# A decoder layer on one core: another order of the last turns on VectorE, GpSimd and ScalarE

### What is the reference?

```python
x = _layernorm(x + _L0_attn_ref(x, ...))        # 16 heads of 16, decayed scores, keys and values through a latent of 64
x = _layernorm(x + _L0_xattn_ref(x, ctx, ctx, mask, ...))   # one head of 64 over 361 context positions
x = _layernorm(x + _L0_ffn_ref(x, ...))         # mixture of experts

def _L0_ffn_ref(x, Wg, bg, W1, b1, W2, b2):     # 16 experts, 256 -> 1024 -> 256
    xf = x.reshape(-1, d)                       # 3200 tokens
    cap = -(-n_tok // n_exp)                    # 200 slots for each expert
    score = jax.nn.softmax(xf @ Wg + bg, axis=-1)
    gate, idx = jnp.max(score, axis=-1), jnp.argmax(score, axis=-1)
    onehot = jax.nn.one_hot(idx, n_exp, dtype=jnp.int32)
    pos = jnp.sum((jnp.cumsum(onehot, axis=0) - 1) * onehot, axis=-1)
    keep = pos < cap
    safe_pos = jnp.where(keep, pos, cap - 1)
    buf = jnp.zeros((n_exp, cap, d), x.dtype).at[idx, safe_pos].add(jnp.where(keep[:, None], xf, 0.0))
    h = jax.nn.relu(jnp.einsum('ecd,edh->ech', buf, W1) + b1[:, None, :])
    y = jnp.einsum('ech,ehd->ecd', h, W2) + b2[:, None, :]
    out = y[idx, safe_pos] * gate[:, None]
    return jnp.where(keep[:, None], out, 0.0).reshape(x.shape)
```

### What was edited?

It is made only for u of 16 and more, the turns behind the loops (`draining`). On VectorE the slots are written ahead of the tokens, and the gates right behind the tokens. On GpSimd the dispatch of the second batch of a pair stands right behind that of the first. On ScalarE the row of batch 2u-10 and its third normalisation stand behind the two copies of cross query and cross output; in the turn 20 that normalisation stands behind both rows.

```diff
+        def draining(u):
+
+            return isinstance(u, int) and u >= B // 2
...
             def body(u):
                 b, p = functools.partial(Batch, u), functools.partial(Pair, u)
-                put_row(b(-10))
+                if not draining(u):
+                    put_row(b(-10))
                 put_turned(b(-4), 1)
                 put_cross_query(b(-6), M0)
-                normalise_third(b(-10))
+                if not draining(u):
+                    normalise_third(b(-10))
                 put_cross(b(-7), M1)
+                if draining(u):
+                    put_row(b(-10))
+                if draining(u) and u < B // 2 + 4:
+                    normalise_third(b(-10))
                 exponents(b(-4), 3)
                 normalise_second(b(-8))
...
                 put_row(b(-9))
+                if draining(u) and u == B // 2 + 4:
+                    normalise_third(b(-10))
                 put_turned_cross(b(-6), M2)
                 normalise_first(b(-5))
                 normalise_third(b(-9))
...
                 slot_bases(p(-5))
+                if draining(u):
+                    put_slots(p(-5))
                 put_tokens(p(-5))
+                if draining(u):
+                    put_gates(p(-5))
                 put_logits(b(-8), M1)
                 first_residual(b(-4), M2)
-                put_gates(p(-5))
+                if not draining(u):
+                    put_gates(p(-5))
                 cross_sums(b(-6))
                 stats(1, b(-4))
                 maxima(b(-2), 0)
                 masked_scores(b(-5), M1)
                 maxima(b(-2), 1)
-                put_slots(p(-5))
+                if not draining(u):
+                    put_slots(p(-5))
                 cross_maxima(b(-5))
...
                 scale_and_shift(1, b(-2))
                 dispatch(b(-8))
+                if draining(u):
+                    dispatch(b(-7))
                 subtract(b(0), 2)
                 scale_and_shift(2, b(-4))
                 subtract(b(0), 3)
-                dispatch(b(-7))
+                if not draining(u):
+                    dispatch(b(-7))
                 scale_and_shift(3, b(-5))
```

### What did one profiled run look like?

The page is one execution under the profiler, slowest core; times in us unless marked ns, Lnnn a source line. Parts: engine busy times, 40 slices in busy tenths (PEclk is TensorE's granted clock), DMA queues, the critical chain, the costliest instruction groups (busy, mean ns, idle before and its releaser), DMA issues. The chain is left out here.

```text
span 614.2 us, 19913 instructions
## 1 busy us (share of the span) xinstructions
PE 560.1 (91%) x5736; PEld 506.0 (82%) x5736; DVE 457.8 (75%) x2111; ACT 378.0 (62%) x993; POOL 328.4 (53%) x560
## 2 busy tenths in 40 slices
PE   4589999999999999999999999519999999999992
PEld 3478888888888888888888787318999999999991
DVE  3267888988988988898898986414787687687782
ACT  1147778877887887887887887414635545545530
POOL 2134465766766765766676675430345535536534
PEclk9679999999999999999999999658999999999996
DMA  7865666656547547556555634522586877877820
GB/s 206 225 175 139 194 193 201 166 148 185 158 133 194 163 134 201 157 138 183 161 143 166 180 94 163 173 76 87 181 267 212 270 253 203 279 241 222 278 70 22
DMA packets 90392, 108.03 MB, mean 176 GB/s; under 512 B 14110, under 2 KB 78419, under 8 KB 90350
## 3 DMA queue, kind: packets, MB, share of 16 engines
q1 hardware_dynamic: 82832, 99.32, 55.2%
q0 software_dynamic: 4096, 5.81, 3.2%
q10 hardware_dynamic: 3422, 2.39, 1.5%
HBM read 81.97 MB, written 26.32 MB: 176 GB/s over the span
## 5 line engine op out<-in xcount | busy, mean ns | idle before, releaser
L1526 POOL TENSOR_TENSOR space<-space,mx 100x400 f32<-100x400 f32 x128 | 108.6, 855 | 86.3 <-DVE mx L1155 85.6
L1155 DVE CUSTOM_DVE_ANT_0 space<-bank,cst 100x100 f32<-100x100 f32 x512 | 102.2, 256 | 10.6 <-issue 5.6
L810 PE MATMUL bank<-bxT,w 128*128 128x200 f32 x512 | 92.0, 339 | 2.1 <-ACT bxT L845 2.1
L810 PEld LDWEIGHTS bank<-bxT,w 128*128 128x128 f32 x512 | 88.7, 194 | 2.6 <-ACT bxT L845 2.6
L832 PE MATMUL bank<-w2h,hh 128*100 128x256 f32 x256 | 72.8, 285 | 0.2 <-issue 0.2
L888 ACT ACTIVATE space<-space 100x400 f32<-100x400 f32 x128 | 68.6, 537 | 7.1 <-POOL space L1526 6.9
L832 PE MATMUL bank<-w2h,hl 128*100 128x256 f32 x256 | 71.8, 281 | 0.0
L832 PE MATMUL bank<-w2l,hh 128*100 128x256 f32 x256 | 71.8, 280 | 0.0
L845 ACT ACTIVATE pT<-bank 100x400 f32<-100x400 f32 x128 | 64.4, 504 | 6.0 <-PE bank L608 5.7
L594 PE MATMUL bank<-cst,space 100*100 100x100 f32 x512 | 65.7, 251 | 0.7 <-ACT space L888 0.7
L1509 POOL TENSOR_TENSOR rs<-ve,half 100x1 f32<-100x1 f32 x96 | 53.8, 561 | 11.6 <-ACT x L912 4.3
(11 more groups left out here) (148 smaller groups left out, 1496.4 us busy)
## 6 DMA issues: line engine op xcount, KB each, us to landing
w<-in_w SPq DMA_DIRECT2D x32, 1024.0 KB, 8.1
cT<-in_ctxT SPq DMA_DIRECT2D x32, 361.0 KB, 3.8
keys_d<-khl SPq DMA_DIRECT2D x64, 100.0 KB, 2.5
kM<-keys_d SPq DMA_DIRECT2D x64, 100.0 KB, 2.8
queries_d<-qhl SPq DMA_DIRECT2D x60, 100.0 KB
qS<-queries_d SPq DMA_DIRECT2D x30, 200.0 KB, 3.0
slots<-empty SPq DMA_DIRECT2D x5, 650.0 KB, 4.5
space<-slots SPq DMA_DIRECT2D x16, 203.1 KB
```

The source lines that it names most:

```text
L810: i = mm(psH[q][:, (j % 2) * CAP:(j % 2 + 1) * CAP], w1[:, r, c, j * P:(j + 1) * P], bxT[:, r, c, :], start=c == 0, stop=c == DC - 1)
L1155: i = dve.tensor_tensor_reduce(sc[:, h, :], psS[g % 2][0:S, j * S:(j + 1) * S], dec, 1.0, -3.0e38, ALU.mult, ALU.max, mx[:, h:h + 1])
L1526: pool.tensor_tensor(quad, quad, mx[:, g * HQ:(g + 1) * HQ].rearrange("p (h o) -> p h o", o=1).broadcast_to([S, HQ, S]), ALU.subtract).the ...
```

### How long did it take before?

| what | value |
|---|---|
| time, median of 3 runs | 616.05 us (615.69 to 617.93) |
| the profiled execution: its own time | 616.01 us |
| its span in the trace | 614.2 us |
| busy TensorE, VectorE, ScalarE, GpSimd | 91%, 75%, 62%, 53% |
| TensorE's transpose of the first expert's rows begins | 413.09 us, after 10.03 us idle |
| granted TensorE clock from 390 to 413 us | 0.50 |
| DMA share in 384:386, 386:388, 388:390, 390:392, 392:394 us | 0.92, 1.04, 1.07, 0.52, 0.17 |
| weights of the second expert, begin of their issue on SyncE | 382.98 us |
| indirect DMA of a row, issue to landing, smallest, median, largest | 2.4, 3.0, 4.9 us |

### What happened to the run time?

The kernel needs nearly the same time, 0.39% less.

The changed kernel takes 614.29 us (median of 12 runs, 613.02 to 615.75), the kernel before 616.14 us (614.81 to 618.62) beside it. The ratio is 0.9961, 95% interval 0.9944 to 0.9977: 1.4 to 3.4 us of 616, 2.4 us by the ratio itself and 1.9 us by the medians. The profiled execution has a span of 613.8 us (614.2 before).

A forecast was written before the change was run, and what follows sets the result against it. A chain of latencies through the last pairs, not TensorE, was taken as the bound; 3.1 to 4.4 us less 0.9 leaves 2.2 to 3.5, plus 0.5 for turn 18, summed as 3.3 us: 612.8 us, range 610.9 to 615.9.

The forecast's parts named there:

- the chain and not TensorE bounds the last turns: Last turns: pairs run as one chain of latencies, slot-table landing, row, next pair's rows, gates, slots, dispatch; TensorE not the limit.
- The first dispatch moves up by 2.3 us: GpSimd, pair 13: slots written right behind the tokens, so the 387.55 us dispatch goes out some 2.3 us sooner.
- 1 to 2.4 us of it are left at the landing: Landing of pair 13's rows: DMA engines full of expert weights, so only 1 to 2.4 us of the sooner dispatch counted.
- the other way: Strongest alternative: landings stay tied to the weight load, only the 0.9 us give-back is left, 617.0 us; no chance given.
- The cross output ahead of the waiting row: ScalarE: copy no longer behind the row that waited 3.85 us; batch 31's second normalisation and logits some 3 us sooner.
- Pair 14's dispatch 3.1 to 4.4 us sooner: GpSimd: gates no longer wait for a logit, two scale-and-shifts remain; the 399.79 us dispatch moves to 395.4 to 396.7.
- Turn 18 may add 0.5 us: Turn 18: earlier copies may add a gain of 0.5 us.
- 0.9 us given back in the last turn: Last turn: batch 30's third normalisation follows both rows; GpSimd's power waits for it ahead of the 405.65 dispatch, costing about 0.9 us.
- the time moves by more than half a per cent: Whole kernel: faster by over 0.5%, chance 0.52; within 0.5% had 0.43, slower 0.05.

### Why was the prediction right in direction and too large in size?

**The outcome and its cause.** The change took about 1.9 us off 616.1 (614.29 against 616.14, ratio 0.9961, interval 0.9944 to 0.9977); 612.8 us, 3.3 us less, was forecast. The cause of the gain is a shorter chain of latencies between the last turns' dispatches: counted from the same instruction in turn 17 (VectorE's `base` of pair 12), the experts' first transpose starts 1.50 us sooner (42.98 against 44.48 us). ScalarE's part alone gives 0.69 us of that distance, VectorE's and GpSimd's parts alone 1.26 us; together they give 0.45 us less than the sum of both, of which 0.30 us lies at the row that waits for the landing; among the kernels with the same order up to that row it scatters by 0.8 us (22.51 to 23.30 us counted from turn 17), so no cause is shown for the difference. It stayed small because rows dispatched 3.04 us sooner landed only 1.28 us sooner, behind the load of the second expert's weights, and because one move in the last turn gave 0.9 us back.

**That the chain and not TensorE bounds the last turns: right.** TensorE is idle for 10.26 us before the experts in the changed kernel, and what is gained at that transpose is carried to the end: from it to the end the span has 201.1 us before (614.2 - 413.09) and 201.3 us after (613.8 - 412.51); in the traces of all eight kernels it is 200.1 to 201.3 us.

**The first dispatch moves up by 2.3 us, and 1 to 2.4 us of it are left at the landing: the first half right, the second wrong, and this is the step that made the sum too large.** The dispatch moved from 387.55 to 385.43 us, and by 3.04 us counted from turn 17, some 0.8 us of it turn 18's. Of the 1.28 us at the row that its landing releases, 0.78 us is turn 18's, which let the weights be issued sooner too; what is left for the sooner dispatch is 0.50 us. It is 0.57 us with VectorE's and GpSimd's parts alone and nothing (-0.06) with two `z2` buffers, so its size is no surer than that. The weights are issued at 383.12 us in the changed kernel, and the rows issued at 385.43 us release their reader only at 392.17 us, 6.74 us later; before it was 4.98 us from 387.55 us. With VectorE's and GpSimd's parts alone it was 6.77 us. With the weights loaded one turn sooner, and nothing else changed in the kernel before, it was 2.80 us. Where the load was in place, the row started 8.9 to 9.6 us behind the issue of the weights in six traces, whether the dispatch had gone out 2.2 or 4.6 us behind it. The second of the two loads landed at 392.3 us before and at 391.7 us after, and the row started at 392.53 and 392.17 us. So the landing was tied to the load and hardly to its own issue. I had taken the load for a tax on a landing that would still follow its issue, and counted 1 to 2.4 us for it; the case in which it does not follow stood in the prediction only as the other way, with no gain at all.

The Trainium skill, DMA: Bandwidth & Descriptors, Queues, rings and completion order, says that each DMA engine takes turns between its queues packet by packet, and that the increment of a semaphore lands only after every earlier write of that DMA engine, across its queues. The first sentence alone would let the small dispatch through beside the load; the second holds its completion back behind the load's writes. The traces fit the second (6.74 us with the DMA engines at a share of 1.0, 2.80 us with them at 0.16), but no run here tells it from plain queueing of the rows.

**The cross output ahead of the waiting row brings batch 31's second normalisation some 3 us sooner: wrong, it was about 1 us.** ScalarE's copy of the cross output had stood behind the row that waits for the landing. It came at 390.20 us instead of 393.34, but VectorE's second residual of batch 31 then waited 4.15 us for something else: the single `z2` buffer, which is free only when ScalarE's second normalisation of batch 30 has read it, and that stands behind the same late row. The residual moved from 394.90 to 394.07 us, and the normalisation from 397.57 to 396.73 us, 1.76 us counted from turn 17, of which 0.78 us is again turn 18's. With two `z2` buffers the residual ran another 2.68 us sooner, waiting for its matmul alone, and from the late row to the next dispatch it took 5.21 us instead of 6.44. An order in the program was changed; a buffer kept the old one.

**Pair 14's dispatch 3.1 to 4.4 us sooner: wrong for the two reasons above.** It was 2.10 us counted from turn 17, 1.3 us without turn 18. That its gates no longer wait for a logit is true (they start at 396.64 us), but GpSimd has its two scale-and-shifts of 1.26 us to do from 395.39 to 397.86 us and dispatches at 398.61, 0.75 us later: from the second residual to this dispatch it is 4.54 us instead of 4.89, so the sooner gates are worth 0.35 us at most.

**Turn 18 may add 0.5 us: right in kind, it was 0.8 us.** With ScalarE's part alone the weights of the second expert, whose issue waits behind a store of turn 18, were issued 0.82 us sooner counted from turn 17, and with the other parts alone 0.16 us. It is the largest single gain in the net 1.50 us.

**0.9 us given back in the last turn: right.** The third normalisation of batch 30 ran at 402.87 us behind the last row, and GpSimd's power, which waits for it, at 403.59 us, when the gates were already being written (403.23 us). The last pair's first dispatch started at 405.35 us. With that normalisation ahead of the last row again the experts started 0.92 us sooner (42.06 against 42.98 us counted from turn 17), and the kernel took 0.9939 of before (0.9916 to 0.9963) against 0.9961 (0.9944 to 0.9977); the intervals overlap, so it is the distance in the traces that shows it.

**The sum.** From this one pair of traces: turn 18 0.78, the landing 0.50, the second residual 0.47, pair 14's dispatch 0.35, the give-back -0.88, and 0.28 us less from the last dispatch to the experts' rows make 1.50 us. The forecast had 0.5 for turn 18, 3.1 to 4.4 for all that comes up to pair 14's dispatch, where 1.32 us were measured, and -0.9 for the give-back. The last 0.28 us can't be laid on the change: in the eight traces of this study that distance lies between 7.15 and 7.44 us, and the kernel before has the longest. The forecast that the time moves by more than half a per cent, held for slightly likelier than not, came out on the other side at 0.39% (0.23 to 0.56).

### What carries over to other kernels?

When a small DMA stands on a chain of latencies, look at what large load was issued just ahead of it: a sooner issue is worth little while the landing comes with the end of the load, and moving the load is worth more (2.3 to 2.4 us counted from turn 17 here), if the turn to which it goes has no small DMA of its own that a later step waits for; here it had one, and the kernel with nothing else changed came out 0.6% slower. Before a step is counted as free because the instruction ahead of it has moved, list all that it waits for, the reader of the buffer that it overwrites included. And when a step is moved behind another in one engine's order, follow who waits for it on a third engine: one normalisation of 0.6 us, moved because it looked idle, held the last dispatch for 0.9 us.

### What did the runs show of the hardware?

An indirect DMA of 100 rows lands 2.4 to 3.2 us after its start with quiet DMA engines, in the last turns and where the weights had been moved away, and releases its reader 5.0 to 7.3 us after it behind two loads of 1 MB each. Its landing then follows the loads: the reader started 8.9 to 9.6 us behind the issue of the first of the two, for dispatches 2.2 to 4.6 us behind it. On GpSimd such a dispatch starts, in the last turns, 0.75 us behind GpSimd's own last instruction, 1.04 us behind a releasing write of VectorE, and 0.30 us behind another dispatch, so that two together hold GpSimd for 3.1 us with the first gap (397.86 to 400.98 us). And a load of 2 MB put into a turn of attention held a row there for 3.7 us in one trace, with TensorE at a mean granted clock of 0.60 in the 6 us behind its pause, and for 2.3 us in another.
